# Reordering all five instruction streams of an attention kernel followed by a recurrence, with one square root moved to GpSimd

**Trace summary.** The page is one execution under the profiler, slowest core; times in us unless marked ns, Lnnn a source line. Parts: engine busy times, 40 slices in busy tenths (PEclk is TensorE's granted clock), DMA queues, the critical chain, the costliest instruction groups (busy, mean ns, idle before and its releaser), DMA issues.

```text
span 782.5 us, 10832 instructions
## 1 busy us (share of the span) xinstructions
PE 618.7 (79%) x3992; PEld 487.7 (62%) x3992; DVE 460.1 (59%) x848; ACT 254.9 (33%) x504; POOL 236.8 (30%) x181
## 2 busy tenths in 40 slices
PE   4058779888897879788898879787979887969544
PEld 3057757666587658677576658665767655846223
DVE  6024255856586567656585658646675658446832
ACT  3014413342253216342434316322534143413011
POOL 3020014331435034413443052513432234213601
PEclk9558858998899889998899889998999889868857
DMA  6985800760048000920075003800093000000000
GB/s 196 107 290 48 91 0 28 63 75 1 28 40 85 28 17 12 108 40 1 28 72 77 0 28 32 90 27 0 3 97 54 0 2 1 15 1 0 14 0 14
DMA packets 43765, 35.47 MB, mean 45 GB/s; under 512 B 28112, under 2 KB 33936, under 8 KB 43600
## 3 DMA queue, kind: packets, MB, share of 16 engines
q1 hardware_dynamic: 43152, 34.58, 32.0%
q10 hardware_dynamic: 576, 0.42, 0.2%
HBM read 13.71 MB, written 2.11 MB: 20 GB/s over the span
## 4 chain that ended last, share of the span: by engine, by line
issue 32%; PE 32%; DVE 17%; POOL 12%; ACT 3%; DMA 2%; SPq 0%; POOLq 0%; DVEq 0%; ACTq 0%
POOL kv L1029 5%; DVE kv L1220 4%; PE bank L392 4%; PE bank L533 3%; PE bank L411 3%; POOL kv L1014 2%; PE bank L469 2%; PE bank L402 2%; DVE kv L1216 2%; PE bank L522 2%; PE bank L420 2%; PE bank L486 2%; PE bank L498 2%; POOL rstd_ln L1002 1%; POOL h_lo L997 1%
## 5 line engine op out<-in xcount | busy, mean ns | idle before, releaser
L1029 POOL TENSOR_TENSOR kv<-r,kv 128x512 f32<-128x512 f32 x64 | 101.8, 1604 | 51.8 <-DVE kv L1220 51.8
L1220 DVE TENSOR_TENSOR_SCAN kv<-w_sh,kv 128x512 f32<-128x512 f32 x64 | 89.0, 1391 | 2.2
L1014 POOL TENSOR_TENSOR kv<-kv,xa 128x512 f32<-128x512 f32 x32 | 37.5, 1176 | 107.4 <-DVE kv L1185 107.3
L469 PE MATMUL bank<-k_stack,q_stack 128*128 128x128 f32 x256 | 50.9, 358 | 19.7 <-issue 19.7
L469 PEld LDWEIGHTS bank<-k_stack,q_stack 128*128 128x128 f32 x256 | 46.0, 265 | 27.3 <-issue 26.8
L533 PE MATMUL bank<-w,prob_T 128*128 128x256 f32 x256 | 60.2, 384 | 0.0
L533 PEld LDWEIGHTS bank<-w,prob_T 128*128 128x128 f32 x256 | 47.5, 190 | 14.7 <-issue 9.2
L1080 DVE TENSOR_REDUCE nmax<-bank 128x4 f32<-128x512 f32 x64 | 42.4, 683 | 21.3 <-PE bank L469 21.3
L1002 POOL TENSOR_TENSOR rstd_ln<-vare,power 128x2 f32<-128x2 f32 x16 | 11.1, 696 | 121.1 <-DVE vare L1153 121.1
L486 PEld LDWEIGHTS bank<-q_stack,k_stack 128*128 128x128 f32 x256 | 36.1, 201 | 15.8 <-DMA q_stack<-nmax_T 7.2
L486 PE MATMUL bank<-q_stack,k_stack 128*128 128x128 f32 x256 | 39.6, 287 | 8.0 <-DMA q_stack<-nmax_T 6.5
(11 more groups left out here) (196 smaller groups left out, 1445.9 us busy)
## 6 DMA issues: line engine op xcount, KB each, us to landing
k_stack<-k_hi SPq DMA_DIRECT2D x32, 256.0 KB, 11.6
h_T<-in_h_T SPq DMA_DIRECT2D x8, 512.0 KB, 3.7
q_stack<-n_hi SPq DMA_DIRECT2D x32, 128.0 KB, 5.1
k_stack<-k_lo SPq DMA_DIRECT2D x16, 256.0 KB, 13.8
x_tok<-in_x SPq DMA_DIRECT2D x8, 256.0 KB, 2.9
q_stack<-n_lo SPq DMA_DIRECT2D x16, 128.0 KB, 7.5
out<-o SPq DMA_DIRECT2D x8, 256.0 KB, 2.2
w<-in_w SPq DMA_DIRECT2D x1, 1024.0 KB, 7.4
```

What stands on the lines that cost most here:

```text
L469: last = mm(psum(f"S{n}")[:, b * KEYS:(b + 1) * KEYS], q_stack[:, n, b, :, :].rearrange("p a l -> p (a l)"), k_stack[:, n, b * KEYS:(b + 1 ...
L1014: tt(m, m, xa[:, :, :, 1:L + 1].rearrange("p h b l -> p (h b) l"), add).then_inc(mixed_done, 1)
L1029: tt(states, r1[:, :, :, :].rearrange("p h b l -> p (h b) l"), states, mult).then_inc(rs_done, 1)
L1220: nc.vector.tensor_tensor_scan(states, w_sh[:, :, :, :].rearrange("p h b l -> p (h b l)"), states, 0.0, mult, add).then_inc(state_done, 1)
```

**Timings so far.**

| | before |
|---|---|
| device time, median of 3 runs | 787.9 us (783.88 to 791.49) |
| the profiled execution's own time | 784.71 us |
| its span in the profile | 782.5 us |
| TensorE matmul (PE) busy | 618.7 us (79%) |
| TensorE weight load (PEld) busy | 487.7 us (62%) |
| VectorE (DVE) busy | 460.1 us (59%) |
| ScalarE (ACT) busy | 254.9 us (33%) |
| GpSimd (POOL) busy | 236.8 us (30%) |
| mean granted clock of TensorE | 0.852 of full speed |

**Task.**

```python
# layer 0: x are the queries, h = concat(context, x) the keys and values; 16 heads of 16 channels
q, k, v = x @ q_w + q_b, h @ k_w + k_b, h @ v_w + v_b
attn = softmax(where(mask, q @ k.T / DH, -inf)) @ v
r = attn @ out_w + out_b + x
n = r * rsqrt(mean(r * r) + 1e-6) * postnorm_w
x = gelu(n @ mlp_w1 + mlp_b1) @ mlp_w2 + mlp_b2 + x
# layer 1: recurrence over the 64 tokens; 32 heads of 8 channels
xa = layer_norm(x);  sx = shift(xa) - xa
m = tanh((xa + sx * maa_x) @ maa_w1) @ maa_w2          # five parts
xw, xk, xv, xr, xg = (xa + sx * (maa_j + m_j) for each part j)
w = exp(-exp(time_decay + tanh(xw @ decay_w1) @ decay_w2))
r, k, v, g = xr @ Wr.T, xk @ Wk.T, xv @ Wv.T, silu(xg @ Wg.T)
y_l = r_l @ (faaaa * k_l v_l^T + s);  s = k_l v_l^T + w_l * s
y = (y - mean8(y)) * rsqrt(var8(y) + 1e-5) * gn_w + gn_b       # group norm
x = x + (y * g) @ Wo.T
xc = layer_norm(x); xk2, xr2 = xc + shift_diff(xc) * fmaa_{k,r}
x = x + sigmoid(xr2 @ fWr.T) * (square(relu(xk2 @ fWk.T)) @ fWv.T)
```

**Modification.** No matrix product, projection or elementwise step of the computation is added or dropped but for the group norm's root. What changes:

- TensorE: the two products `v_proj` go from before `turn_norm` to the very end of the iteration; `scores` 0 and 1 come ahead of `turn_xa`; `turn_max` comes ahead of the projections v and k of the recurrence; `out_proj` comes earlier, and `ffn_value`, `v_rep(6)`, `gate_proj` and `v_rep(7)` stand between it and `turn_norm`. The banks follow: v0 and v1 move to the banks of m2 and m3.
- VectorE: the row maxima are taken in pairs and earlier; the residual of `out` comes ahead of `scan(4)`; `v_out` stands at the end, around `ln_norm`; the Newton iterations of `widen` are gone.
- GpSimd: `group_power` takes the root of all 64 columns with one `pow`; `h_low` comes after the five `add_xa`; one memset of `k_stack` comes here from VectorE.
- ScalarE: `widen` copies the root out to the heads' channels, at the end; `max_T` comes first after `h_high`.
- SyncE, at the start only: the loads of x, `out_w` and `w2` follow the first stacks.

```diff
 BANK_USES = [
-    ["S0", "S4", "nT", "ST3", "ST5", "den1", "v0", "m0", "mlp0"],
-    ["S1", "S5", "ST0", "num0", "ST6", "q", "v1", "m1", "mlp1"],
-    ["S2", "S6", "ST1", "den0", "ST7", "k0", "out", "m2"],
-    ["S3", "S7", "ST2", "ST4", "num1", "k1", "norm", "m3"],
+    ["S0", "S4", "nT", "ST3", "ST5", "q", "m0", "mlp0"],
+    ["S1", "S5", "ST0", "num0", "ST6", "den1", "out", "m1", "mlp1"],
+    ["S2", "S6", "ST1", "den0", "ST7", "k0", "norm", "m2", "v0"],
+    ["S3", "S7", "ST2", "ST4", "num1", "k1", "m3", "v1"],
...
 # TensorE, both()
+                if a: scores(0, g0); scores(1, g0)
                 if b: turn_xa(g1)
-                if a: scores(0, g0); scores(1, g0)
                 if c: turn_rstd(g2)
-                if a: scores(2, g0)
+                if a: scores(2, g0); scores(3, g0); scores(4, g0); scores(5, g0)
                 if b:
                     maa(g1)
-                if a: scores(3, g0); scores(4, g0)
+                if a: scores(6, g0); scores(7, g0)
                 if b: mix_pair(MIX_ORDER[0:2], g1)
                 if c: w_out(g2)
-                if a: scores(5, g0)
                 if b: mix_pair(MIX_ORDER[2:4], g1)
-                if a: scores(6, g0); scores(7, g0)
+                if a: turn_max(g0)
                 if b: proj("v", 2, wv, g1); proj("k", 1, wk, g1)
-                if a: turn_max(g0)
                 if b: mix_gate(g1); proj("r", 3, wr, g1); decay1(g1)
...
                 if ahead: q_proj(g0 + 1)
-                if b: v_rep(4, g1)
                 if c: ffn_recept(g2)
                 if a: attend(1, g0)
+                if b: v_rep(3, g1)
+                if ahead: k_proj(0, g0 + 1)
+                if b: v_rep(4, g1)
+                if ahead: k_proj(1, g0 + 1)
                 if b: v_rep(5, g1)
-                if ahead: k_proj(0, g0 + 1); k_proj(1, g0 + 1)
-                if b: v_rep(6, g1)
+                if a: out_proj(g0)
                 if c: ffn_value(g2)
-                if b: v_rep(7, g1)
-                if a: out_proj(g0)
-                if ahead: v_proj(0, g0 + 1); v_proj(1, g0 + 1)
+                if b: v_rep(6, g1); gate_proj(g1); v_rep(7, g1)
                 if a: turn_norm(g0)
-                if b: gate_proj(g1)
-                if a: mlp_up(0, g0); mlp_up(1, g0)
                 if b: y_sum(0, g1)
-                if a: mlp_up(2, g0); mlp_up(3, g0)
+                if a: mlp_up(0, g0); mlp_up(1, g0); mlp_up(2, g0); mlp_up(3, g0)
                 if b: y_sum(1, g1)
...
                 if a: mlp_down(1, g0)
+                if ahead: v_proj(0, g0 + 1); v_proj(1, g0 + 1)
...
 # ScalarE
+            def widen(g):
+                act.wait_ge(gpow_done, g + 1)
+                fn(g_wide.rearrange("p t (n s) -> p (t n) s", s=S),
+                   g_rstd[:, :].unsqueeze(2).broadcast_to([P, TT * NH1, S]), ACT.Copy).then_inc(gwide_done, 1)
...
 # GpSimd
+            def group_power(g):
+                taken(pool, "var", g)
+                tt(g_rstd[:, :], gv[:, :], power[:, :], ALU.pow).then_inc(gpow_done, 1)
...
                     for t in range(4, S): read_state(t, g1)
+                    group_power(g1)
                 if a: ln_power(0, g0)
...
 # VectorE
-            def widen(g):
-                taken(dve, "var", g)
-                ts(g_rstd[:, :].bitcast(i32), gv[:, :].bitcast(i32), -0.5, float(0x5f3759df), mult,
-                   add).then_inc(newton_done, 1)
-                for n in range(3):
...
+                if a: row_max(0, g0); row_max(1, g0)
                 if b:
                     shifted(0, "xa", xa, sx, g1)
                     maa_in(g1)
-                if a: row_max(0, g0)
                 if c: group_norm(g2)
-                if a: row_max(1, g0); row_max(2, g0)
+                if a: row_max(2, g0); row_max(3, g0)
                 if c: gated(g2)
-                if b: mix_m(MIX_ORDER[0], g1)
-                if a: row_max(3, g0)
-                if b: mix_m(MIX_ORDER[1], g1)
-                if a: row_max(4, g0)
+                if a: row_max(4, g0); row_max(5, g0)
+                if b: mix_m(MIX_ORDER[0], g1); mix_m(MIX_ORDER[1], g1)
+                if a: row_max(6, g0); row_max(7, g0)
                 if c:
                     residual("wo", x2[:, :, :], x1[:, par, :, :], None, g2)
                     stats_2(x2, g2); ln_var(1, g2)
                 if b: mix_m(MIX_ORDER[2], g1)
-                if a: row_max(5, g0)
-                if b: mix_m(MIX_ORDER[3], g1)
                 if c: ln_norm(1, x2, xh2, g2)
-                if a: row_max(6, g0); row_max(7, g0)
-                if b: v_low(g1); mix_m(MIX_ORDER[4], g1); r_u_k(g1)
+                if b: mix_m(MIX_ORDER[3], g1); v_low(g1); mix_m(MIX_ORDER[4], g1); r_u_k(g1)
...
                 if ahead: k_low(0, g0 + 1); k_low(1, g0 + 1)
+                if a: residual("out", res, x_ob[:, :, :], xob_done, g0)
+                if b: scan(4, g1)
+                if a: rms_mean(g0)
                 if c: value_gated(g2)
-                if b: scan(4, g1)
-                if a: residual("out", res, x_ob[:, :, :], xob_done, g0)
-                if ahead: v_out(0, g0 + 1); v_out(1, g0 + 1)
-                if a: rms_mean(g0)
                 if b: scan(5, g1)
...
                 if a: mlp_out(0, x1[:, par, :, :], g0)
-                if b: var_out(g1); widen(g1)
-                if a: mlp_out(1, x1[:, par, :, :], g0); ln_var(0, g0); ln_norm(0, x1[:, par, :, :], xh, g0)
+                if b: var_out(g1)
+                if a: mlp_out(1, x1[:, par, :, :], g0); ln_var(0, g0)
+                if ahead: v_out(0, g0 + 1)
+                if a: ln_norm(0, x1[:, par, :, :], xh, g0)
+                if ahead: v_out(1, g0 + 1)
```

More of the change, by code:

```diff
@@ L52 @@
 MIX_ORDER = (2, 1, 3, 0, 4)
-SETUP = 11
+SETUP = 10
 L1_CONST = 4
@@ L102, in build @@
         gn_half = sb("gn_half", [P, 2, H])
-        power = sb("power", [P, TT])
+        power = sb("power", [P, TT * NH1])
         ones = sb("ones", [P, 32])
@@ L170, in build @@
         sq = ruk
-        gv, g_rstd, g_t = (sb(n, [P, TT * NH1]) for n in ("gv", "g_rstd", "g_t"))
+        gv, g_rstd = (sb(n, [P, TT * NH1]) for n in ("gv", "g_rstd"))
         z = sb("z", [P, H, T])
@@ L234, in build @@
         picked_done, rden_done, att_done = (sem(n) for n in ("picked_done", "rden_done", "att_done"))
-        row_in, mask_out = sem("row_in"), sem("mask_out")
+        row_in, mask_out, stack_clear = sem("row_in"), sem("mask_out"), sem("stack_clear")
         xob_done, xb2_done = sem("xob_done"), sem("xb2_done")
@@ L244, in build @@
         s0_done, state_done, rs_done = sem("s0_done"), sem("state_done"), sem("rs_done")
-        sq_done, newton_done, gwide_done = sem("sq_done"), sem("newton_done"), sem("gwide_done")
+        sq_done, gpow_done, gwide_done = sem("sq_done"), sem("gpow_done"), sem("gwide_done")
         z2_done, z_done = sem("z2_done"), sem("z_done")
@@ L263, in build @@
         wg_in, fwr_in = (kv[:, 6 + i, :, :].rearrange("p (k b) l -> p k (b l)", k=H) for i in range(2))
-        L0_LATER = [(ident, "ident"), (out_w, "out_w"), (w2, "w2")]
+        L0_LATER = [(out_w, "out_w"), (w2, "w2")]
         SMALL = [(b1, "b1"), (rows, "rows"), (cols, "cols"), (parity, "parity")]
@@ L342, in _ @@
             sp.dma_start(mask_i[:, :], io["mask"]).then_inc(mask_in, 16)
-            load_x(0)
-            for dst, name in L0_LATER:
-                sp.dma_start(dst[:], io[name]).then_inc(l0_w, 16)
+            sp.dma_start(ident[:, :], io["ident"]).then_inc(l0_w, 16)
             sp.wait_ge(setup, SETUP)
@@ L352, in _ @@
             stacks(0)
+            load_x(0)
             load_h(1)
+            for dst, name in L0_LATER:
+                sp.dma_start(dst[:], io[name]).then_inc(l0_w, 16)
             for dst, k, m in w1_parts:
@@ L466, in scores @@
                         pe.wait_ge(row_in, 32)
+                        pe.wait_ge(stack_clear, 1)
                 room(pe, f"S{n}", g)
@@ L474, in turn_max @@
                 if first(g):
-                    pe.wait_ge(l0_w, 16 * len(L0_LATER))
+                    pe.wait_ge(l0_w, 16)
                 taken(pe, "S7", g)
@@ L491, in attend @@
                 taken(pe, f"ST{R * h + R - 1}", g)
-                taken(pe, "v1", g - 1)
+                if h == 0:
+                    taken(pe, "v1", g - 1)
                 for use in ("num", "den"):
@@ L502, in out_proj @@
             def out_proj(g):
+                if first(g):
+                    pe.wait_ge(l0_w, 16 * (1 + len(L0_LATER)))
                 pe.wait_ge(att_done, g * H + H)
@@ L702, in both @@
                 if c: turn_xc(g2)
+                if b: decay2(g1); v_centred(g1); bonus_sum(g1); v_rep(0, g1)
                 if a: scores_T(0, g0); scores_T(1, g0)
[L704 to L708, removed]
+                if b: v_rep(1, g1)
+                if a: scores_T(2, g0); scores_T(3, g0)
                 if c: ffn_key(g2)
-                if b: v_rep(1, g1)
@@ L711, in both @@
```

(41 more changed lines are left out.)

**Effect.** The kernel now needs 3.0% more time.

The changed kernel is slower: 810.68 us (median of 4 runs, 804.04 to 815.81) against 786.4 us for the kernel before in the same comparison (4 runs, 783.88 to 791.49). The ratio is 1.0296, 95% interval 1.0192 to 1.0399, so slower by more than 1%; whether by more than 2% the interval leaves open.

What follows compares the result with a forecast made beforehand. TensorE was taken to bound the iteration, busy 73.78 of 85.30 us. Waits given back less new waits left 5 to 6 us, plus 0.5 from the clock; over about seven iterations 35 to 40 us, giving 750 us, range 730 to 775.

Steps and rivals of the forecast that it cites:

- I take most of the 696 ns as fixed cost: GpSimd's pow over two columns takes 696 ns; mostly fixed cost was assumed for the new pow over 64 columns.
- the rival: GpSimd: pow cost proportional to columns, 22 us, delays the layer norm's pow, 12 us an iteration uncovered; about 830 us; slower 0.06.
- The Newton steps sat in VectorE's idle time and bring little themselves: VectorE: removing the Newton steps of the group norm's root was claimed to bring little; no size given.
- nearly all of 9.0 us: TensorE: three waits, at the layer norm, RMS norm and maxima, make 9.0 us an iteration, nearly all given back.
- half of 2.5 us: TensorE: of the other 2.5 us of waiting in an iteration, half was to be given back.
- new waits: Out projection about 1 us, second y sum 1 to 1.5 us, gate mix about 1 us, taken from the gain.
- 0.5 us from the clock: TensorE: some 0.5 us an iteration gained from the clock, besides the waits.
- The three turns: TensorE's waits at the layer norm (3.1 us), RMS norm (2.6 us) and maxima (3.3 us), to be covered or removed by reordering.

**Why the prediction was wrong, though it had the size of the order's gain.**

**The main cause.** The group norm's root was moved from VectorE to a single `pow` on GpSimd over 64 columns, and this instruction takes 10.55 us. GpSimd takes its queue in turn, so the layer norm's `pow` over two columns, which TensorE needs to begin the next iteration, starts 5.9 us after its input is ready. With this instruction alone exchanged for the ten small VectorE steps, and all of the new order kept, the kernel takes 742.49 us where the changed one takes 810.68: the `pow` costs 68 us. Put into the old order, with no other change than the move of the copy that widens the root, it raises the time from 786.87 to 837.36 us. Over half of the columns (half of the scaling is then left out) it takes 5.43 us, and the new order runs in 749.19 us.

**The step that failed: "I take most of the 696 ns as fixed cost."** The prediction had only the `pow` over two columns at 696 ns, named the danger (22 us, if the cost went with the columns; about 830 us in all) and gave slower just 6 chances in 100. The runs show 0.3 to 0.4 us of fixed cost and 160 ns a column, so nearly half of those 696 ns went with the columns, and 64 columns take 10.55 us. The mechanism of the rival (the layer norm's `pow` held up in the queue) was the right one; its price was twice too high, since about half of the 696 ns is fixed: it had 12 us of wait left over an iteration, and TensorE waits 5.2. That the result, 810.68 us, still lies near its 830 is partly luck: the forecast of 750 us and 5.2 us in each of seven iterations add up to some 786 us only (an estimate), and the rest is what the rival didn't count: the clock, and the end of the program, where nothing covers the `pow`. A trace with one size can't part fixed from proportional cost. The trace had a second hint: GpSimd's multiply over 512 columns took 1.6 us, so a common step over two columns would have nearly no proportional part, and most of the 696 ns would have seemed fixed by that; but this says nothing of `pow`. Two unknowns and one number don't bear a chance as low as 6 in 100. The Trainium skill's "GPSIMD Engine Reference", section 4.1 (Engine selection), puts GpSimd at about half of VectorE's speed for adding and multiplying; no sentence of it gives a cost of `pow`. The traces here show the root to be 4 times dearer there: 10.55 us against 2.53 us for ten dependent VectorE steps over the same 64 columns.

**"The Newton steps sat in VectorE's idle time and bring little themselves": right, and it should have weighed more.** With the new order they run in 2.53 us, and in the iteration read VectorE still idles 0.76 us behind them before its next input comes. Taking them away could free nothing there, while the place of the `pow` on GpSimd's queue lay ahead of the critical small one. The move had next to no gain to set against its cost.

**The order of the engines: the total near, in part by luck.** The prediction gave the new order 35 to 40 us, an end at 750 us. Without the `pow` it gives 44.4 us and ends at 742.49 us. Its own terms don't give its sum: nearly all of 9.0 us and half of 2.5 us back, less 3 to 3.5 us of new waits, leave some 6 to 7 us an iteration and not 5 to 6; and 5 to 6 us with 0.5 us from the clock are 38 to 46 us over seven iterations and not 35 to 40. The three turns did come out as it said: in the steady iterations the turn of the layer norm, covered by v's projection and two scores, waits no more (3.1 us before), nor do the turn of the RMS norm and that of the row maxima (2.6 and 3.3 us before).

**The split of that gain: wrong.** The prediction had waits give 5 to 6 us an iteration and the clock 0.5 us. A whole iteration went from 85.30 to 77.17 us. TensorE's busy time fell from 73.78 to 68.76 us, 5.0 us, for the same products at a clock of 0.98 instead of 0.90, and its idle time from 11.5 to 8.4 us, 3.1 us. So the clock gave more than the waits: the prediction had the waits too high by 2 to 3 us and the clock too low by 4.5, and that the two errors go opposite ways is why its total came near. Over the whole span TensorE's busy time fell by 30.3 us (618.7 to 588.4) and its idle time by 11.0 (163.8 to 152.8). When the `pow` comes into the new order in place of the ten small steps, half of the loss is the clock's: busy time rises by 35.6 us (588.4 to 624.0) and idle time by 35.7 (152.8 to 188.5). In the old order the same `pow` raised idle time by 51.5 us and busy time by 2.0 only, where the clock was low already (0.852 over the span, 0.833 with it); that this is the reason is an argument, not tested. So the `pow` costs 50 us in the old order and 68 in the new one. Sixteen score products right behind the gap took 3.65 us; without the gap they took 1.98 us. The Trainium skill's "TensorE: Matmul & The Clock Gate", Part 1, says that an array that has been idle is set to 1.2 GHz; by that, the trace agrees: the clock was 0.58 over the 9.3 us behind the 5.2 us gap, and 1.00 in the same stretch without it.

**The new waits.** The prediction looked for 1 us at the out projection, 1 to 1.5 us at the second y sum (for the last scans) and 1 us at the gate mix (for v's low part). The last came as 1.1 us. In place of the first wait, the second k projection waits 0.94 us for VectorE, busy in the attention's output, to free its bank. The second y sum didn't wait in the steady iterations. The first one did, 2.8 us: it shares a bank with the gate, and VectorE frees the gate only behind a scan and the low part of the norm's rows, for which it waits 1.3 us itself, since ScalarE makes them from the turn that stands right ahead of this y sum. That was a rule of the bank list, readable before, which the prediction passed over. With the first y sum put back behind half of the MLP's first layer, on top of the new order with the ten VectorE steps, the kernel takes 734.96 us, 7.5 us less; 1.0 us for the norm's rows and 0.4 us for GpSimd take half of the wait's place.

**The opening and the end.** Nothing was counted for either. In the changed kernel the opening came out at -0.4 us. The end grew by 9.1 us: TensorE stood for 11.6 us from the last variance to the turn of its root, where it had stood 3.3 us, with nothing left to lay over it. The new order had its own part in that: with the ten VectorE steps in place of the `pow` the opening was 2.8 us longer than before and the end 3.1 us. A cost that is covered inside the iteration can be bare in the last one.

**What to carry to other kernels.**

Before an instruction moves to another engine, its duration there at its own size must be known, since one size of the same instruction doesn't tell how it grows; and the question to put to the queue is which short, critical instruction stands behind it, more than how idle the engine is. Work that sits in an engine's idle time is free there, and moving it has little to gain. When an order is redone to close gaps of TensorE, the clock behind the gaps is a term of the sum of its own; here it gave more than the gaps when they were closed, and took next to nothing when a gap grew in an order whose clock was low already.

**What the runs showed that was not expected.**

- GpSimd's `pow` costs 160 ns a column of 128 rows beside 0.3 to 0.4 us, measured at 2, 32 and 64 columns (702, 5,432 and 10,553 ns); GpSimd's multiply over 512 columns takes 1.4 to 1.6 us on average.
- The VectorE instructions within that `pow` weren't held up: the addition at 444.89 us took 0.43 us as ever, and the variance over two columns at 446.10 us 0.17 us. Within a memset on GpSimd they were. In the opening the memset of `k_stack`, moved to GpSimd, ran from 9.42 to 12.95 us, and a VectorE instruction over two columns, which took 0.15 us before, didn't end until 12.97:

```profile
9.40 0.09 DVE L1333 TENSOR_SCALAR gn_half<-cols 128x4 f32<-128x4 f32 x1
9.42 3.55 DVE L1334 TENSOR_SCALAR q_bias<-cols 128x2 f32<-128x2 f32 x1
9.42 3.53 POOL L1055 MEMSET k_stack<- 16x4096 f32 x1
...
13.05 0.80 PE L440 MATMUL bank<-h_hi,qkv_hi 128*128 128x256 f32 x2 [13.05 <-DVE qkv_lo L1337]
```

  So the first matrix product begins at 13.05 us instead of 11.17, though 3.5 us of work had been taken off VectorE's list. That the memset is the cause is read from the times; no run took it back. The Trainium skill's "Advanced Engine Details and Errata", section Mode Summary, says that VectorE's second port to SBUF is shared with GpSimd, and that GpSimd's instructions and those VectorE instructions that use two ports block each other. The trace agrees in so far as the two engines' instructions end together (12.95 and 12.97 us); that it is this port wasn't tested.
- Equal iterations of one execution of the changed kernel took 86.01 and 89.44 us, with the clock at 0.90 and 0.85 and nearly the same idle time (12.0 and 11.5 us). A small difference read from one iteration can be the clock's.
